# A graph layer on one core: rows normalized in place and begun before all variances are there

### Which function is being tuned?

```python
h = maximum(layernorm(x), 0)
m = clifford(h[src] * rel[type], msg_w, msg_b) * sigmoid(rel[type] @ gate_w + gate_b)
m = m * maximum(deg_src[src] * deg_dst[dst], 1) ** -0.5
out = x + clifford(h + segment_sum(m, dst), upd_w, upd_b)
```

### Which lines change?

- Rows begin when 56 of the 98 tiles have their scales (`EARLY`, 28 groups counted); the other 42 squares run between the first 21 pairs, and TensorE takes five counts in three pairs, so that 42 pairs share it with counts.
- Layer norm writes `acc` in place; x is loaded a second time, pair by pair, for the sum. The scaling by the degree is then one multiplication and waits for the transposes, not for the sum with x. VectorE does 12 of the lots, ScalarE two (5 and 10).
- The bias product uses three two-byte parts of the bias. Digits of the source ids and their comparisons are two-byte integers.
- Four counts come before the first transposes of the lists. Stores of lists and weights are issued from SP, the gates are worked out behind the rows, and the last three lots of `acc` are cleared in `stage_4` by VectorE.

```diff
-        ALONE = 42
-        BY_DVE = 9
-        MIXED = (z.NT - ALONE) // 2
+        ALONE = 28
+        EARLY = 4
+        SECOND = 68
+        MIXED = -(-(z.NT - ALONE) * 3 // 5)
+        ACT_LOTS = [5, 10]
+        DVE_LOTS = [lot for lot in range(LOTS) if lot not in ACT_LOTS]
...
-        iota_2 = sb("iota_2", [P, P, 2], BF16)
-        src_lo = sb("src_lo", [P, z.FLAT], BF16)
-        src_hi = sb("src_hi", [P, z.FLAT], BF16)
+        iota_2 = sb("iota_2", [P, P, 2], I16)
+        src_lo = sb("src_lo", [P, z.FLAT], I16)
+        src_hi = sb("src_hi", [P, z.FLAT], I16)
...
+                def load_row(pair):
+                    s = pair % 2
+                    at_least(sp, x_added, pair - 1)
+                    if pair < PAIRS - 1:
+                        sp.dma_start(x_row[:, s, :, :], io["x"][pair * (2 * P):(pair + 1) * (2 * P), :].rearrange(
+                            "(t p) d -> p t d", p=P)).then_inc(x_row_in[s], 16)
+                    else:
+                        sp.dma_start(x_row[:, s, 0, :], io["x"][pair * (2 * P):pair * (2 * P) + P, :]).then_inc(x_row_in[s], 16)
+                        sp.dma_start(x_row[0:z.LAST, s, 1, :], io["x"][z.NP - P:z.N, :]).then_inc(x_row_in[s], 16)
...
+                def store_lot(n):
+                    lot = DVE_LOTS[n]
+                    sp.wait_ge(dve_rows, n + 1)
                     sp.dma_start(dram["h_tab"][lot * LOT * P:(lot + 1) * LOT * P, :].rearrange("(t p) d -> p t d", p=P),
                                  acc[:, lot * LOT:(lot + 1) * LOT, 0:z.DX]).then_inc(hs_out[batch_of[lot]], 16)
...
+                load_row(0)
+                load_row(1)
+                lots = 0
+                for pair in range(PAIRS):
+                    if pair >= MIXED:
+                        sp.wait_ge(norm_col, 1)
+                        while lots < 2 + pair - MIXED:
+                            store_lot(lots)
+                            lots += 1
+                    store_pair(pair)
+                    if pair + 2 < PAIRS:
+                        load_row(pair + 2)
+                for n in range(lots, len(DVE_LOTS)):
+                    store_lot(n)
...
+                act.wait_ge(bias_cut, 4)
+                nc.scalar.copy(bias[0:1, :], b_part[0:1, 0, :]).then_inc(bias_ready, 1)
+                nc.scalar.copy(bias[32:33, :], b_part[32:33, 1, :]).then_inc(bias_ready, 1)
+                nc.scalar.copy(bias[64:65, :], b_left[64:65, 1, :]).then_inc(bias_ready, 1)
...
+                def squares(m):
+                    n, k = divmod(m, PART)
+                    if k == 0:
+                        mean(n)
+                    c = PARTS[n] * PART + k
+                    at_least(act, square_ready, m + 1 - len(junk))
+                    nc.scalar.activation(junk[m % len(junk)], acc[:, c, 0:D], ACT.Square, bias=minus_mean[:, c:c + 1],
+                                         accum_out=square[:, c:c + 1]).then_inc(square_ready, 1)
...
+                def layernorm(pair):
+                    act.wait_ge(ln_ready, 2 if pair * 2 < EARLY * PART else 4)
+                    for tile in (pair * 2, pair * 2 + 1):
+                        last = nc.scalar.activation(acc[:, tile, 0:D], acc[:, tile, 0:D], ACT.Relu,
+                                                    bias=shift[:, tile:tile + 1], scale=rstd[:, tile:tile + 1])
+                    last.then_inc(h_ready, 1)
...
+                def scale(n):
+                    lot = ACT_LOTS[n]
+                    act.wait_ge(norm_ready, 1)
+                    act.wait_ge(h_turned, lot_done(lot))
+                    for k in range(lot * LOT, lot * LOT + LOT):
+                        last = nc.scalar.activation(acc[:, k, 0:D], acc[:, k, 0:D], ACT.Copy, scale=src_norm[:, k:k + 1])
...
+                for m in range(EARLY * PART):
+                    squares(m)
+                root(0, EARLY * PART, EARLY * PART)
+                layernorm(0)
+                layernorm(1)
+                turned_back(0)
+                left, lots = EARLY * PART, 0
+                for pair in range(PAIRS):
+                    if pair == MIXED:
+                        act.wait_ge(deg_ready, 1)
+                        nc.scalar.activation(src_norm[:, :], src_norm[:, :], ACT.Sqrt).then_inc(root_ready, 1)
+                    if pair + 1 < PAIRS:
+                        turned_back(pair + 1)
+                    if pair + 2 < PAIRS:
+                        layernorm(pair + 2)
+                    row(pair)
+                    if pair == 10:
+                        load_rel()
+                    if left < z.NT:
+                        squares(left)
+                        squares(left + 1)
+                        left += 2
+                        if left == z.NT:
+                            root(EARLY * PART, z.NT, z.NT)
+                    if pair > MIXED and lots < len(ACT_LOTS) and PAIRS - pair <= 2 * (len(ACT_LOTS) - lots) and (
+                            lot_done(ACT_LOTS[lots]) <= pair + 2):
+                        scale(lots)
+                        lots += 1
+                for n in range(lots, len(ACT_LOTS)):
+                    scale(n)
+
...
-                act.wait_ge(ln_ready, 2)
-
-                def layernorm(pair, s):
-                    at_least(act, h_turned, pair - 1)
-                    for k in range(2):
-                        tile = ds(pair * 2 + k, 1)
-                        last = nc.scalar.activation(h[:, s, k:k + 1, :], acc[:, tile, 0:D], ACT.Relu,
-                                                    bias=shift[:, tile], scale=rstd[:, tile])
-                    last.then_inc(h_ready, 1)
...
-                for lot in range(BY_DVE, LOTS):
-                    act.wait_ge(x_added, (lot * LOT + LOT - 1) // 2 + 1)
-                    for k in range(lot * LOT, lot * LOT + LOT):
-                        last = nc.scalar.activation(acc[:, k, 0:D], acc[:, k, 0:D], ACT.Relu,
-                                                    bias=shift_n[:, k:k + 1], scale=rstd_n[:, k:k + 1])
-                    last.then_inc(act_rows, 1)
...
+                def add_x(pair):
+                    s = pair % 2
+                    pool.wait_ge(row_ready, pair + 1)
+                    pool.wait_ge(x_row_in[s], 16 * (pair // 2 + 1) + (16 if pair == PAIRS - 1 else 0))
+                    nc.gpsimd.tensor_tensor(base_row[:, s, :, :], base_row[:, s, :, :], x_row[:, s, :, :], ALU.add).then_inc(x_added, 1)
+
+                def clear(n):
+                    lot0, lot1 = batches[n]
+                    pool.wait_ge(hs_out[n], 16 * (lot1 - lot0))
+                    nc.gpsimd.memset(flat(acc[:, lot0 * LOT:lot1 * LOT, :]), 0.0).then_inc(cleared, 1)
+
+                for n in range(EARLY + 2):
+                    row_sums(n)
+                add_x(0)
+                add_x(1)
+                pool.wait_ge(x_in[EARLY + 2], 16)
+                pool.wait_ge(total_ready, EARLY + 2)
...
+                first_fold(EARLY + 2, 0, PART // 2)
+                add_x(2)
+                first_fold(EARLY + 2, PART // 2, PART)
+                add_x(3)
+                for n, half in enumerate(HALVES):
+                    fold(half)
+                    if n < 2:
+                        add_x(4 + n)
+                last_fold(EARLY + 2)
...
                             mm = nc.tensor.transpose(ps_turn[s][:, (2 * k + a) * P:(2 * k + a + 1) * P],
-                                                     h[:, s, k, a * P:a * P + P], t["ident"][:, :])
+                                                     acc[:, 2 * pair + k, a * P:a * P + P], t["ident"][:, :])
...
-                        part = ps_out[s][:, k * D:k * D + D]
-                        nc.tensor.matmul(part, minus_ones[:, :], upd_b2[:, :], start=True, stop=False)
+                        nc.tensor.matmul(ps_out[s][:, k * D:k * D + D], ones_b[:, :], bias[:, :], start=(k == 0), stop=False)
+                    pe.wait_ge(t_ready, pair + 1)
+                    for k in range(2):
                         for a in range(2):
-                            mm = nc.tensor.matmul(part, h_t[:, s, (2 * k + a) * P:(2 * k + a + 1) * P], upd_k[:, a, :],
-                                                  start=False, stop=(a == 1))
+                            mm = nc.tensor.matmul(ps_out[s][:, k * D:k * D + D], h_t[:, s, (2 * k + a) * P:(2 * k + a + 1) * P],
+                                                  upd_k[:, a, :], start=False, stop=(k == 1 and a == 1))
                     mm.then_inc(summed, 1)
 
                 pe.wait_ge(zeros, 1)
                 nc.tensor.matmul(ps_deg[:, 0:HI], zero_b[:, :], zero_b[:, 0:HI], start=True, stop=False)
...
+                for n in range(SLOTS):
+                    count(n, n)
...
+                turn(0)
+                counts = ALONE
+                for pair in range(PAIRS):
+                    if pair + 1 < PAIRS:
+                        turn(pair + 1)
```

(145 more changed lines are left out.)

139 lines of the change are left out of this document (68 added, 71 removed).

### What does the profiler show before the change?

One profiled execution on the slowest core, in us unless ns is written; L12 is line 12 of the kernel. 1 busy time (PEld: TensorE's weight loads), 2 busy tenths in 40 slices (PEclk: granted clock), 3 DMA queues, 4 the chain that ended last, 5 costly groups with the idle time before them and its releaser, 6 DMA issues. The chain is left out here.

```text
span 2420.8 us, 54890 instructions
## 1 busy us (share of the span) xinstructions
PE 2286.5 (94%) x18531; PEld 2194.3 (91%) x18531; DVE 2033.7 (84%) x2591; ACT 1886.9 (78%) x2529; POOL 1653.5 (68%) x1721
## 2 busy tenths in 40 slices
PE   5699939999999999999999999999999999999998
PEld 4588639999999999999999999999999999999977
DVE  8987928888888888888888888888888888888877
ACT  5844668888888888888888888888888888888755
POOL 6522477777777777777777777777777777777612
PEclk9699969999999999999999999999999999999999
DMA  9011655455455555544554555544554444554466
GB/s 305 14 57 57 200 164 133 131 132 133 132 131 131 132 130 132 131 131 132 130 131 132 132 131 133 132 131 131 132 131 132 131 132 131 131 132 130 118 218 212
DMA packets 244015, 328.05 MB, mean 136 GB/s; under 512 B 33513, under 2 KB 190453, under 8 KB 243985
## 3 DMA queue, kind: packets, MB, share of 16 engines
q0 software_dynamic: 78624, 218.57, 34.2%
q1 hardware_dynamic: 156765, 101.58, 14.3%
q10 hardware_dynamic: 8596, 7.52, 1.0%
HBM read 287.00 MB, written 40.55 MB: 135 GB/s over the span
## 5 line engine op out<-in xcount | busy, mean ns | idle before, releaser
L824 POOL DMA_INDIRECT hrow<-h_tab,idx x1563 | 1478.2, 946 | 478.1 <-issue 474.6
L926 PE MATMUL ps_rel<-table,one 128*128 128x258 f32 x12504 | 1607.7, 284 | 73.4 <-ACT one L877 44.5
L926 PEld LDWEIGHTS ps_rel<-table,one 128*128 128x128 f32 x12504 | 1544.8, 190 | 92.5 <-issue 90.6
L1009 DVE TENSOR_TENSOR ps_rel<-ps_rel,hrow 128x771 f32<-128x771 f32 x521 | 502.8, 965 | 249.2 <-DMA hrow<-h_tab,idx 158.1
L862 ACT CAST high<-ps_rel 128x771 fp32r<-128x771 f32 x521 | 419.2, 805 | 335.6 <-DVE ps_rel L1009 334.4
L869 ACT ACTIVATE one<-typ_b,rel_id 128x768 fp32r<-128x768 f16 x783 | 676.3, 930 | 2.9 <-DMA typ_b<-typ_row 2.9
L877 ACT ACTIVATE one<-one 128x2304 fp32r<-128x2304 f32 x261 | 556.6, 2133 | 0.0
L1013 DVE TENSOR_TENSOR low<-ps_rel,high 128x771 fp32r<-128x771 f32 x521 | 500.8, 961 | 29.6 <-ACT high L862 2.7
L945 PE MATMUL ps_sum<-high,member 128*128 128x258 f32 x1563 | 397.0, 282 | 2.4 <-DVE acc L1027 2.4
L945 PE MATMUL ps_sum<-low,member 128*128 128x258 f32 x1563 | 396.2, 282 | 0.0
L945 PEld LDWEIGHTS ps_sum<-high,member 128*128 128x128 f32 x1563 | 296.5, 190 | 2.7 <-issue 2.6
(11 more groups left out here) (126 smaller groups left out, 1041.0 us busy)
## 6 DMA issues: line engine op xcount, KB each, us to landing
typ_b<-typ_row SPq DMA_DIRECT2D x261, 192.0 KB, 3.4
hrow<-h_tab,idx POOLq DMA_INDIRECT x1563
base_out<-work SPq DMA_DIRECT2D x49, 256.0 KB, 2.2
acc<-in_x SPq DMA_DIRECT2D x6, 1792.0 KB, 14.9
h_tab<-acc SPq DMA_DIRECT2D x9, 899.5 KB, 5.4
row<-base_out SPq DMA_DIRECT2D x14, 512.0 KB, 4.1
out<-done_row POOLq DMA_DIRECT2D x14, 512.0 KB, 4.8
row<-base_out SPq DMA_DIRECT2D x14, 384.0 KB, 3.5
```

The lines of the kernel that those rows point to most:

```text
L824: nc.gpsimd.indirect_dma_start(rows, None, dram[table], bass.IndirectOffsetOnAxis(ap=index, axis=0)).then_inc(landed, 16)
L926: mm = nc.tensor.matmul(ps_rel[q % 2][:, c, 0:z.DM], one[:, g, k, col:col + P], t["table"][:, k, a, :], start=(k == 0 and a == 0), stop=(k ...
L1009: nc.vector.tensor_tensor(product, product, hrow[:, odd, places(q), :], ALU.mult).then_inc(msg_ready[q], 1)
```

### How fast was the old version?

| | |
|---|---|
| median of 3 runs | 2427.45 us (2427.04 to 2428.68) |
| the profiled execution | 2422.45 us, span 2420.8 us |
| mean granted TensorE clock | 0.979 of full speed |
| PE / DVE / ACT / POOL busy | 2286.5 / 2033.7 / 1886.9 / 1653.5 us |
| `prepare` ends, `stage_4` begins | 337.63 us after the start |

### What was predicted before the run?

TensorE was to set the pace to the clamp, VectorE behind it: first turn 79 us, pairs 172 us, degrees 251 us, 64.7 us to the flag, next stage near 317 us, about 21 us sooner; 2406 us, range 2389 to 2418.

### Did it help?

The kernel now needs 1.8% less time.

The changed kernel takes 2385.78 us (median of 4 runs, 2381.35 to 2386.14) against 2427.24 us: a ratio of 0.9824, 95% interval 0.9807 to 0.9841.

What follows compares the result with a forecast made beforehand.

Steps and rivals of the forecast that it cites:

- The first turn: First stage, TensorE's transposes of the first row pair: forecast to move from 109.04 us to about 79 us.
- The pair that carries counts: First stage, TensorE setting the pace: 42 pairs at 4.1 us, 172 us, where a pair took 4.65 us before.
- Later than before: Clamp of the degrees: forecast near 251 us against 239.41 us before, but with 7 pairs left in place of 21.
- Behind it VectorE is the path: After the clamp: VectorE's work sets the flag near 316 us, and the next stage starts near 317 us.
- Clamp to flag: VectorE after the degrees: 69.9 us before, less 14.7 us of relu, plus 9.5 us for 21 tiles, 64.7 us.
- mostly idle: Transfers while rows are made: the second read of x was said to fit into them; no size given.

Runs made afterwards that it cites:

- the late start: The changed kernel, but rows begin only when all 98 squares are taken and 44 groups are counted: 2409.92 us, ratio 0.9935 to the kernel before.

### Why was the prediction wrong in size and right in direction?

**The main cause.** The next stage begins 40.7 us sooner: 11.4 us are gained up to the clamp of the degrees (the point at which all counts are there and the table can be scaled and stored), 29.4 us behind it, where 7 pairs of rows are left in place of 21. Two parts of the change carry this: rows that begin when 56 of 98 variances are there, and the two-byte bias product. With all variances before the first row the kernel took 2409.92 us in place of 2385.78 us, with the four-byte bias put back 2405.76 us, and with both undone 2423.49 us, a ratio of 0.9997 (0.9988 to 1.0007) to the kernel before. By the ratios to the kernel before on the same chip, the two cost about 27 and 23 us alone and 42 us together. Each of these runs also holds a longer clash of VectorE with GpSimd than the changed kernel, so how the 41.5 us divide between the two parts is not shown.

**The first turn, forecast near 79 us, came at 72.84 us.** The forecast moved 42 squares and the gates behind the start, 20.7 and about 8 us (which gives 80 us rather than 79). That happened: the stretch from the first square's mean to the last square shrank by 20.1 us (from 50.2 to 30.1 us), and the way from there to the turn by 5.2 us (from 8.9 to 3.7 us). The other 10.8 us the forecast did not have: ScalarE comes to the first squares sooner, as it waits 0.73 us for TensorE's products of the weights where it waited 8.26 us. The first mean before and after:

```profile
49.91 0.21 ACT L365 ACTIVATE minus_mean<-total 128x14 f32<-128x14 f32 x1 [3.97 <-issue]
...
39.07 0.21 ACT L391 ACTIVATE minus_mean<-total 128x14 f32<-128x14 f32 x1
```

**The pair that carries counts, forecast at 4.1 us, took 3.70 us.** This term of the sum was mis-sized most, 0.4 us times 42 pairs, 17 us of the forecast's error, and it is what carried the time out of the range. That TensorE sets this pace was right: it was busy 49.64 of 50 us from 150 to 200 us. The forecast took a third of a count and some 0.3 us off. Measured on a pair with two counts, the kernel before took 4.66 us, the new loop with the old bias product 4.27 us, with the two-byte product 3.87 us; one count less in one pair of three brings the mean to 3.70 us. So the rest of the new loop was worth about as much as the two bytes. The traces place that share between the first bias product and the next turn (2.65 us before, 2.26 us in the new loop with the old bias product); that both bias products now stand together ahead of the wait is a likely reason, and wasn't tried alone.

**"Later than before" for the degrees was wrong.** The clamp was forecast near 251 us and came at 228.04 us, 11.4 us sooner than before, by the two terms above.

**"Behind it VectorE is the path" was the step that failed in its mechanism.** The forecast let the next stage follow the flag, VectorE's last instruction of the stage, by 1 us. Clamp to flag took 49.2 us, not 64.7: scaling a tile with one column takes 0.29 us (24.8 us for 84), where 0.45 us was carried over from the form with two columns. But that did not matter either: with a second column put back a tile took some 0.4 us, one of them 7.93 us beside a clear, the flag came 10 us later, and the kernel took 2385.01 us. The next stage starts 19.6 us behind the flag, and what it waits for is the last store of the table: it landed at 296.3 us, 0.6 us before the next stage began. The forecast had the transfers "mostly idle", which holds while rows are made (0.45 of the DMA engines, 139 GB/s) and not behind the clamp, where 14 lots of 0.9 MB, seven row stores and seven loads fill them (1.07, 301 GB/s). Clears and waits lie close behind. With lots stored earlier and the clears put behind the row adds the last store landed 7 us sooner, and three clears in a row, to 298.51 us, took that back (2385.38 us); without the last seven loads of x it landed 2.3 us sooner, and so the next stage began (2380.54 us, inside the noise).

**How the sum came out.** 317 us forecast, less 6 for the start, 17 for the pairs, 15.5 for VectorE, and 18.6 more between flag and next stage, is 297 us; 296.89 us was measured. From the clamp on, 66 us were forecast and 68.9 us came, but by luck: VectorE's chain was forecast 15.5 us too long and the wait for the stores, 18.6 us, was left out. So the miss of 20 us lies in the start and the pairs.

**Why the early start pays although the clamp does not need it.** With the late start the clamp came at 222.35 us, 5.7 us sooner than in the changed kernel, and the stage still ended 26 us later. 16 pairs lay behind the clamp in place of 7; their turns came late, so VectorE's last lot started at 286.91 us, and it then shared its time with GpSimd's clears. What an early start gives is fewer rows behind the point from which everything is stored.

**What stays open.** With late rows, the end of VectorE's scaling and its checks run beside GpSimd's clears, a clash of some 18 us (21.00 us for a lot that takes 2.34 us without it) that the changed kernel does not have in that size. Holding the clear back until the last lot was scaled left 2409.96 us (late start) and 2421.29 us (late start and old bias): the clash moved to VectorE's next instructions. So how much of the early start's 27 us is the clash, and whether the other parts hold a share that it hides, wasn't settled. Some 10 us at least are not the clash, by an estimate from the late start's trace: GpSimd's clears, which took their usual time there, ended at 306.72 us, 9.8 us after the changed kernel's next stage had begun. The bias product's 23 us are mixed in the same way: 14.3 us of its trace are the later clamp, and a row add that stood beside VectorE's scaling for 19.88 us, in place of 10.12 us, makes a part of the rest.

### What carries over to other kernels?

When a pipeline of rows runs beside other work and a burst of stores follows a common point, count how many rows are left behind that point and how full the transfers are there: the last store set the end here, not the chain of the busiest engine. A pace that repeats 42 times deserves its own sum from a timeline, with gaps between instructions, rather than from mean durations: 0.4 us a pair was 17 us. Before a chain is called the path, look at what the block's end still waits for behind it.

### What did the runs show of the hardware?

While GpSimd clears, a VectorE instruction can take as long as the clear: a cast of 128x262 that takes 0.30 us took 7.46 us beside a clear of 7.62 us, and a lot of seven tiles 21.0 us in place of about 2. Not every instruction does: beside the changed kernel's clear from 263.17 to 270.79 us two instructions with two tensor inputs kept their 1.79 us, and one with a single tensor went from 0.98 to 3.71 us. It goes the other way too. While VectorE scaled, a row add of GpSimd in the changed kernel, 1.27 us elsewhere, took 10.12 us, and SP's next store waited for it:

```profile
245.25 10.12 POOL L550 TENSOR_TENSOR work<-work 128x512 f32<-128x512 f32 x1 [8.22 <-ACT work L424]
```

The Trainium skill's page "SBUF — State Buffer" (SBUF: two separate sides) calls the port pair that both share an exclusive lock, held for the whole instruction; the trace agrees for the cast, 7.46 beside 7.62 us. The add waited through many instructions of VectorE: it ended at 255.37 us, 1.1 us after VectorE's run of 77 tiles (254.24 us). Two adds earlier in that run took 1.40 and 1.45 us; why they got in is not shown.

Pieces of 512 B, written into table rows 1028 B apart, filled the DMA engines (1.21) at 156 GB/s, whole rows of 1028 B (1.10) at 281 GB/s: halving the bytes of a row saved little time.

One-hot comparisons of two-byte integers took as long as those of two-byte floats: 1.212 against 1.215 us for 128x2048.
